# A transformer block on one core: a late rotation moved from VectorE to GpSimd, with three reorderings

### What is the reference?

```python
def ada_rms(x, t, w, tw):
    n = x * rsqrt(mean(square(x), -1, keepdims=True) + 1e-6)
    return n * (w * (1.0 + t @ tw.T))[:, None, :]

h = ada_rms(x, cond, ln1_w, ln1_tw)
q, k, v = heads(h @ Wq.T), heads(h @ Wk.T), heads(h @ Wv.T)   # 8 heads of 32; one k and one v
q, k = apply_rope(q, pos), apply_rope(k, pos)                # x * cos + rot * sin
attn = softmax(q @ k.T / sqrt(32))                           # 32 x 32 for each batch and head
x = x + (attn @ v) @ Wo.T
h = ada_rms(x, cond, ln2_w, ln2_tw)
return x + (silu(h @ Wg.T) * (h @ Wu.T)) @ Wd.T              # inner width 1024
```

### What was edited?

For groups 2 and 3 the product with the cosine (`late_rotate_a`) and the sum (`late_add`) are issued on GpSimd instead of VectorE. For group 2 both stand behind the last `low_hidden` of group 0; for group 3 they stand behind `low_hidden` 4 and 5 of group 1. Three orders change on VectorE and ScalarE besides: tile 1's maximum and subtraction stand ahead of both `spread_v` of group 0, `hidden(g, 6)` of groups 1 and 2 stands behind `add_attention(a, 0)`, and `high_gu(1)` stands ahead of `copy_probT(0, 0, 1)`.

```diff
--- before.py
+++ after.py
@@ -695,23 +695,6 @@
                 dve.tensor_tensor(by_row(below[:, span(c, n, HG * P)]), s, t.unsqueeze(2).broadcast_to([P, rows, SEQ]),
                                   ALU.subtract).then_inc(below_ready, n)
 
-            def late_rotate_a(g):
-
-                ts = slice(g * CT, (g + 1) * CT)
-                dve.wait_ge(table_ready, 3 * (g - 1))
-                q = qkv_sb[:, ts, 0:QK].rearrange("p c (h d) -> p c h d", d=HD)
-                a = rot_a[:, :, :].rearrange("p c (h d) -> p c h d", d=HD)
-                dve.tensor_tensor(a, q, cos[:, ts].rearrange("p t u d -> p t (u d)").unsqueeze(2)
-                                  .broadcast_to([P, CT, HEADS + 1, HD]), ALU.mult).then_inc(late_a, 1)
-
-            def late_add(g):
-
-                dve.wait_ge(late_b, 2 * (g - 1))
-                dve.wait_ge(late_a, g - 1)
-                dve.wait_ge(qkT_ready, CT * g)
-                dve.wait_ge(kbd_ready, CT * g)
-                dve.tensor_tensor(qk_rot[:, :, :], rot_a[:, :, :], rot_b[:, :, :], ALU.add).then_inc(late_qk, 1)
-
             def invert(g, c, n):
                 ns = span(c, n, HG)
                 dve.wait_ge(ctx_ready, done(g, c, n))
@@ -822,10 +805,10 @@
             turn_qk(0, 1, 1)
             take_max(0, 0, 1)
             take_below(0, 0, 1)
+            take_max(0, 1, 1)
+            take_below(0, 1, 1)
             spread_v(0, 0)
             spread_v(0, 1)
-            take_max(0, 1, 1)
-            take_below(0, 1, 1)
             invert(0, 0, 1)
             normalise(0, 0, 1)
             turn_ctx(0, 0, 1)
@@ -889,8 +872,11 @@
                     gated(g, 5)
                     hidden(g, 5)
                 gated(g, 6)
-                hidden(g, 6)
+                if g == 0:
+                    hidden(g, 6)
                 add_attention(a, 0)
+                if g:
+                    hidden(g, 6)
                 add_attention(a, 1)
                 gated(g, 7)
                 hidden(g, 7)
@@ -901,8 +887,6 @@
                 for c in range(CT):
                     low_x2(a, c)
                 if b < GROUPS:
-                    late_rotate_a(b)
-                    late_add(b)
                     turn_qk(b, 0, CT)
             g = GROUPS - 1
             for m in range(CHUNKS):
@@ -1024,8 +1008,8 @@
             high_gu(0)
             copy_qkv(2, 0)
             exps(0, 0, 1)
+            high_gu(1)
             copy_probT(0, 0, 1)
-            high_gu(1)
             exps(0, 1, 1)
             copy_qkv(2, 1)
             copy_probT(0, 1, 1)
@@ -1162,6 +1146,20 @@
                 pool.tensor_tensor(b[:, :, :, to], q[:, :, :, frm],
                                    sin[:, half, ts].unsqueeze(2).broadcast_to([P, CT, HEADS + 1, HALF]),
                                    ALU.mult).then_inc(late_b, 1)
+
+            def late_rotate_a(g):
+                ts = tiles(g)
+                q = qkv_sb[:, ts, 0:QK].rearrange("p c (h d) -> p c h d", d=HD)
+                a = rot_a[:, :, :].rearrange("p c (h d) -> p c h d", d=HD)
+                pool.tensor_tensor(a, q, cos[:, ts].rearrange("p t u d -> p t (u d)").unsqueeze(2)
+                                   .broadcast_to([P, CT, HEADS + 1, HD]), ALU.mult).then_inc(late_a, 1)
+
+            def late_add(g):
+                pool.wait_ge(late_b, 2 * (g - 1))
+                pool.wait_ge(late_a, g - 1)
+                pool.wait_ge(qkT_ready, CT * g)
+                pool.wait_ge(kbd_ready, CT * g)
+                pool.tensor_tensor(qk_rot[:, :, :], rot_a[:, :, :], rot_b[:, :, :], ALU.add).then_inc(late_qk, 1)
 
             def first_spread_k(c):
                 pool.wait_ge(qkT_ready, c + 1)
@@ -1222,6 +1220,8 @@
             low_hidden(0, 6)
             late_rotate_b(2, 1)
             low_hidden(0, 7)
+            late_rotate_a(2)
+            late_add(2)
             spread_k(2)
             for g in range(1, GROUPS - 1):
                 a, b = g + 1, g + 2
@@ -1237,7 +1237,11 @@
                     late_rotate_b(b, 0)
                     late_rotate_b(b, 1)
                 low_hidden(g, 4)
+                if b < GROUPS:
+                    late_rotate_a(b)
                 low_hidden(g, 5)
+                if b < GROUPS:
+                    late_add(b)
                 low_hidden(g, 6)
                 root_2(a)
                 low_hidden(g, 7)
```

### Where does the old version spend its time?

One profiled execution on the slowest core, in us unless ns is written; L12 is line 12 of the kernel. 1 busy time (PEld: TensorE's weight loads), 2 busy tenths in 40 slices (PEclk: granted clock), 3 DMA queues, 4 the chain that ended last, 5 costly groups with the idle time before them and its releaser, 6 DMA issues.

```text
span 108.7 us, 2352 instructions
## 1 busy us (share of the span) xinstructions
PE 103.1 (95%) x748; PEld 95.4 (88%) x748; DVE 73.3 (67%) x180; ACT 50.8 (47%) x136; POOL 56.3 (52%) x88
## 2 busy tenths in 40 slices
PE   5969999999998999999999999999999999999990
PEld 4847777769898999999999999899999999999990
DVE  1475895789999965967999337889983355666311
ACT  5074659778636265214672552235534523444300
POOL 1005786489899989625289641272533400555500
PEclk9999999999999999999999999999999999999999
DMA  2799999810000000000020000000200000300011
GB/s 78 149 359 414 309 312 406 323 42 0 0 0 3 0 6 0 0 0 9 0 97 0 0 3 6 0 0 0 97 0 6 0 0 0 106 0 0 0 48 48
DMA packets 3707, 7.66 MB, mean 71 GB/s; under 512 B 624, under 2 KB 1648, under 8 KB 3696
## 3 DMA queue, kind: packets, MB, share of 16 engines
q1 hardware_dynamic: 3552, 7.51, 20.2%
q10 hardware_dynamic: 144, 0.01, 0.1%
HBM read 6.47 MB, written 1.05 MB: 69 GB/s over the span
## 4 chain that ended last, share of the span: by engine, by line
PE 66%; DVE 2%; issue 1%
PE ps_gu L415 34%; PE ps_a L265 4%; PE ps_a L267 4%; PE ps_d L267 4%; PE ps_d L266 4%; PE ps_a L266 4%; PE ps_d L265 4%; PE ps_a L368 3%; PE ps_s L380 3%; PE ps_t L380 2%; PE ps_s L339 2%; DVE probT L677 1%; PE ps_s L394 1%; PE ps_t L394 1%; DVE xk L803 0%
## 5 line engine op out<-in xcount | busy, mean ns | idle before, releaser
L1120 POOL TENSOR_TENSOR hf_l<-hf,hf_h 128x256 fp32r<-128x256 f32 x32 | 23.9, 752 | 22.7 <-ACT hf_h L1001 22.7
L415 PE MATMUL ps_gu<-h_h,wgu_h 128*128 128x256 f32 x120 | 25.3, 292 | 0.0
L415 PE MATMUL ps_gu<-h_l,wgu_h 128*128 128x256 f32 x120 | 23.9, 280 | 0.0
L415 PE MATMUL ps_gu<-h_h,wgu_l 128*128 128x256 f32 x120 | 23.9, 280 | 0.0
L994 ACT ACTIVATE th<-ps_gu 128x256 f32<-128x256 f32 x32 | 12.2, 380 | 23.7 <-PE ps_gu L415 23.3
L781 DVE SCALAR_TENSOR_TENSOR sg<-th,ps_gu 128x256 f32<-128x256 f32 x32 | 13.2, 411 | 11.6 <-ACT th L994 11.5
L415 PEld LDWEIGHTS ps_gu<-h_h,wgu_h 128*128 128x128 f32 x120 | 18.8, 188 | 0.3
L415 PEld LDWEIGHTS ps_gu<-h_l,wgu_h 128*128 128x128 f32 x120 | 18.4, 188 | 0.0
L415 PEld LDWEIGHTS ps_gu<-h_h,wgu_l 128*128 128x128 f32 x120 | 18.3, 188 | 0.0
L1001 ACT ACTIVATE hf_h<-hf 128x256 fp32r<-128x256 f32 x32 | 13.2, 412 | 8.2 <-DVE hf L790 8.1
L790 DVE TENSOR_TENSOR hf<-sg,ps_gu 128x256 f32<-128x256 f32 x32 | 13.5, 421 | 1.1
(11 more groups left out here) (142 smaller groups left out, 196.1 us busy)
## 6 DMA issues: line engine op xcount, KB each, us to landing
wgu<-in_w_gu SPq DMA_DIRECT2D x4, 512.0 KB, 10.2
xt<-in_xT SPq DMA_DIRECT2D x4, 256.0 KB, 6.9
wd<-in_w_d SPq DMA_DIRECT2D x2, 512.0 KB, 13.4
out_x<-xk SPq DMA_DIRECT2D x3, 256.0 KB, 2.1
pb<-in_pack_b SPq DMA_DIRECT2D x1, 576.0 KB, 6.7
xk<-in_x_tok SPq DMA_DIRECT2D x2, 256.0 KB, 8.6
xk<-in_x_tok SPq DMA_DIRECT2D x1, 512.0 KB, 12.2
wqkv<-in_w_qkv SPq DMA_DIRECT2D x1, 320.0 KB, 5.7
```

What stands on the lines that cost most here:

```text
L415: mm = pe.matmul(ps_gu[:, slot % RING, part, cols], w[:, m, span(part * KH + k, 1, P)], h[:, k, cols], start=(step == 0 and k == 0), stop= ...
L1120: pool.tensor_tensor(hf_l[:, m], hf[:, m], hf_h[:, m].bitcast(F32), ALU.subtract).then_inc(hf_lo, 1)
```

### How long did it take before?

| | before |
|---|---|
| median of 3 executions | 110.68 us (110.44 to 112.31) |
| profiled execution, its own time | 110.44 us |
| profiled execution, span | 108.7 us |
| TensorE matmuls busy | 103.1 us (95%) |
| VectorE busy | 73.3 us (67%) |
| ScalarE busy | 50.8 us (47%) |
| GpSimd busy | 56.3 us (52%) |
| granted TensorE clock | 1.0 in the whole span |

### What was predicted before the run?

TensorE was taken as the bound, busy 103.1 of 108.7 us. Terms 0.2 + 0.4 + 1.2 - 0.2 + 0.1 = +1.7 us on 110.68 gave about 112.3 us, 8 times in 10 between 111.0 and 113.8.

### Did it help?

Run time went up by 1.1%.

| | before | after |
|---|---|---|
| median | 110.63 us (9 executions, 110.03 to 112.34) | 111.83 us (9 executions, 111.22 to 113.72) |
| ratio | | 1.0109, 95% interval 1.0078 to 1.0141 |
| profiled execution, its own time | 110.44 us | 111.32 us |
| its span | 108.7 us | 109.5 us |
| VectorE / GpSimd busy | 73.3 / 56.3 us | 70.2 / 61.9 us |

The change makes the kernel about 1.2 us slower. Of every kernel some executions ran at a granted clock of 0.982 to 0.985 and took 1 to 2.5 us longer; the medians include them and the ratios leave them out, except for one of 112.63 us in the kernel with group 3 moved at the place of the change.

The account below looks back on a forecast made before the run.

Parts of the forecast that it names:

- VectorE's time buys almost nothing, since TensorE is the bound: Whole kernel: work taken off VectorE can hardly be won back; group 3's scores lose their 0.23 us key wait, -0.2 us.
- The length of the operations on GpSimd: Group 2's rotation: each 576-column operation takes 1.4 us (1.2 to 1.6) on GpSimd, against 0.75 on VectorE.
- strongest way to the other side: GpSimd needs only 1.1 us per operation, pieces 5 and 6 come nearly in time, lost key wait pays: 110.6 us.
- Group 2's scores: Product and addition end near 47.95, transpose near 48.9, keys near 49.6; the scores began at 49.20: +0.4 us.
- Chunk 6 of group 1: Group 3's rotation between hidden pieces 4, 5 and 6: piece 6 ends near 64.3, TensorE wants it at 63.40: +0.9 us.
- the +0.3 at the turning of x: Behind piece 6, the root and ScalarE's scaling end near 66.3; turning of x, 65.20 before, adds about 0.3 us.
- The reordered prologue: Tile 1's start: V copies behind the subtraction, context matmuls near 16.7 instead of 16.20; +0.2 us at first gate and up.
- The later hidden piece 6: It delays group 3's squares by up to 0.9 us, most of it slack: +0.1 us.
- The rival explanation: GpSimd and VectorE slow each other wherever moved operations stand; group 3 behind piece 7: +0.4 us or more; no chance given.

### Why was the prediction right, and where its terms were off?

The main cause: the product with the cosine and the sum take 1.43 to 1.45 us each on GpSimd instead of 0.75 on VectorE, and they stand ahead of two results for which TensorE has little slack: the keys of group 2, which before were ready 0.93 us ahead of their matmuls, and the low part of chunk 6 in group 1, ready 1.98 us ahead (61.42 against 63.40). Of the 1.2 us that the change costs, 1.07 lie between the first gate and up matmul and the last matmul, and a kernel with the moves alone, without the reorderings, needs as long there within 0.01 us (82.77 us, before 81.70). Timed, the moves alone gave a ratio of 1.0087 (1.0056 to 1.0119), the reorderings alone 1.0004 (0.9981 to 1.0027).

The prediction was 112.3 us, slower but within 2%, as the sum of five terms; measured were 111.83 us. The direction and the two places were right. The sum, +1.7 us (which makes 112.4 rather than 112.3), was half a microsecond too high: the cost at group 2's scores and the gain at group 3's were larger than forecast, the other three costs smaller. Group 2's cost was 0.36 us too low and that of group 1's chunk 6 with the turning of x behind it 0.48 too high, so part of the closeness of the total is luck.

- **VectorE's time buys almost nothing, since TensorE is the bound.** Right. VectorE was relieved of 3.1 us, and of that TensorE won only the wait for group 3's keys. Predicted -0.2, measured -0.35 between the turning of x and group 3's scores. The profile showed 0.23 us of idle time there. That idle is counted from the modelled end of the matmul before, while a matmul that need not wait starts before that end (after the change at 71.56, with the matmul before it running from 71.44 to 71.72), so removing the wait gave more than the line said.
- **The length of the operations on GpSimd**, estimated at 1.4 us (1.2 to 1.6) from the low parts' 0.70 us for 256 columns. Right: 1.43 to 1.45. In proportion to the columns 0.70 us would have made 1.58, and the prediction does not say how it came to 1.4. Its strongest way to the other side, 1.1 us for each operation and no net cost, did not come about. The Trainium skill, "GPSIMD Engine Reference", section 4.1 Engine selection, states that GpSimd is about 2 times slower than VectorE on elementwise operations with two inputs; the traces here agree, with 1.43 to 0.75 us.
- **Group 2's scores.** Predicted +0.4, measured +0.76. Counted from the first gate and up matmul, the keys end 1.43 us later than before, and of their lead of 0.93 us 0.26 is needed for the handover. This cost was put too low, and the step that failed is the end of the chain: the prediction let the scores start when the spreading of the keys ended. The trace shows the keys ending at 49.47 and the scores starting at 49.73. These 0.26 us of handover stood in the trace before too, in group 3 (keys until 70.39, scores from 70.65). The remaining 0.1 us is the chain itself, which ended that much later than forecast. Two runs bear the chain out: with group 2 moved alone the stretch grew by 0.74 us and was not made up later; with the product alone on GpSimd and the sum back on VectorE (0.76 us) the keys came in time and the stretch grew by 0.05.
- **Chunk 6 of group 1.** Predicted +0.9 and another +0.3 at the turning of x behind it; measured +0.72 for both, 0.66 ahead of chunk 6 and 0.06 behind it. The +0.9 was sound for the wait by itself: with group 3's two operations moved alone it was 0.92, and 0.98 with the turning of x. Two steps failed. One is the addition. The delay at group 2's scores makes TensorE arrive 0.54 us later at the matmuls of group 2's attention output in these two traces (60.07 against 59.53), while GpSimd's low part 4 starts only 0.26 us later (59.57 against 59.31). So group 2's delay hides 0.28 us of group 3's. The separate costs, 0.76 and 0.59, make 1.35, and together they are 1.07. The other is the +0.3 at the turning of x, which did not wait: ScalarE's scaling ended at 66.39, and TensorE came to it at 66.46, 0.12 us after starting the matmul before, the same step as before the change (65.08 to 65.20).
- **The reordered prologue** (tile 1's maximum and subtraction ahead of the copies of V). Predicted +0.2; measured about 0.1 (9.42 and 9.43 us with it, 9.29 to 9.39 without, from tile 1's scores to the first gate and up matmul). The mechanism was there: the context matmuls of tile 0 started 0.49 us later relative to tile 1's scores in the kernel with the reorderings alone, but those of tile 1 only 0.14 later (3.27 us behind the scores, before 3.13).
- **The later hidden piece 6** (`hf` of chunk 6, now formed behind the first attention addition). Predicted +0.1; from group 3's scores to its turning of x the changed kernel takes 15.92 us, and so does the kernel with the moves alone, so it cost nothing there. With the reorderings alone the stretch is 16.06 us, before 15.99, with no wait in it; what these 0.07 us are stays open. In group 1 it did not set chunk 6's time either: `hf` was ready at 61.89 and its high part at 62.35, while GpSimd was free for it at 63.73.

The rival explanation, that the moved operations cost the same wherever they stand because the two engines slow each other, fell with one run: group 3's product and sum on GpSimd behind the last low part of group 1, instead of between the low parts, took just as long (1.44 and 1.43 us). VectorE shows nothing of it either: with all four operations moved its busy time fell by 3.1 us, and the four had taken 3.0. With group 3's two at the late place the kernel took 110.44 us, a ratio of 0.9959 (0.9932 to 0.9986) to the kernel before. Why this one is faster by 0.4% is not settled; its trace accounts for 0.05 us.

### What carries over to other kernels?

When the bound engine is another one, work moved from a fast helper to a slower one is judged by what stands behind it in the slower engine's order: list each result behind the insertion point with the time at which the bound engine takes it, and put the work behind the last result with little slack. Add a handover for each change of engine in such a chain; here it was 0.26 us from the spread keys on GpSimd to TensorE. Two delays on one path are not added: the first one moves the time at which the bound engine comes to the second.

### What did the runs show of the hardware?

The moved operations took 1.42 to 1.45 us at every place, beside VectorE operations that read at most one operand from SBUF. But one low part of group 0 was visibly stretched, with the change and without: the longest of the 32 took 1.18 us in both traces, the median one 0.74. This is the kernel with only group 2's product moved; VectorE writes a low part of the down weights from two operands in SBUF while GpSimd works on hidden pieces 5 and 6:

```profile
41.86 1.88 POOL L1121 TENSOR_TENSOR hf_l<-hf,hf_h 128x256 fp32r<-128x256 f32 x2
...
42.45 0.69 DVE L797 TENSOR_TENSOR wd_l<-wd,wd_h 128x512 fp32r<-128x512 f32 x1
```

In the kernel with both of group 2's operations moved, the second of the two stands alone:

```profile
42.26 1.18 POOL L1121 TENSOR_TENSOR hf_l<-hf,hf_h 128x256 fp32r<-128x256 f32 x1
```

It took 1.18 us where the others take a median of 0.74, 0.44 more, beside a VectorE operation of 0.69 us. In the kernel before, a 512-column low part of the down weights on GpSimd took 1.73 us beside another such VectorE operation (0.68 us) and 1.29 without one. Low parts beside VectorE's transpose of the probabilities, which reads one operand from SBUF, kept their 0.74 us through 0.70 us of overlap. The Trainium skill, "GPSIMD Engine Reference", section 1 Specifications, states that GpSimd's interfaces to SBUF are shared with VectorE and that VectorE instructions with two SBUF inputs contend for them; this row agrees. The sum that the change moved is such an instruction, and so is the product, so on VectorE they too could stretch a GpSimd operation; before, GpSimd had nothing to do beside the sum. No run here tested that by itself.
